# Message loop of a graph network: rows turned half a group ahead, one product block per half, first gathers moved into the degree stage

### Which function is being tuned?

```python
h = relu(layernorm(x))                                  # 12500 x 32
m = concatenate([h[src], edge_attr], axis=1)            # 200000 x 48
m = maximum(m @ w1a + b1a, 0.0)                         # 200000 x 96
m = m @ w1b + b1b
s = segment_sum(m, dst, num_segments=12500)
# a small network of [h, s / count] per node gives the new x
# then, ten times, with h2 = relu(layernorm(x)):
#   f = 0.9 * segment_sum((f * src_norm)[src], dst) * dst_norm + 0.1 * h2
```

### Which lines change?

The rows' tile and its semaphores are made before the degree stage (sorted_degrees), which now stands behind the layer norm and the store of the row table; the gathers of the first two groups are issued there, and GpSimd's loop begins with group 2. The indices of a group are copied two groups ahead, before the third quarter of the one-hots. TensorE turns rows by halves of a group: the first half of the next group in the middle of a group, the second at its beginning, behind the first half's product; there is one product block (8 columns) for each half. The one-hots have four buffers in place of two, and the run additions go with the second and third quarter of the one-hots in place of the first and second. The last two groups stand outside TensorE's loop. Two tiles of a later stage are laid over tiles of the edges.

```diff
+class Rows:
+    def __init__(self, nc, ctx, tag):
+        self.rows = ctx.enter_context(nc.sbuf_tensor(f"rows_{tag}", [P, SLOTS, G, 64], FP32))
+        self.gathered = [ctx.enter_context(nc.semaphore(f"gathered{s}_{tag}")) for s in range(SLOTS)]
+    def gather(self, pool, b, s, idx, columns):
+        for c in columns:
+            pool.indirect_dma_start(out=self.rows[:, s, c, 0:DN], out_offset=None, in_=b.dram.table,
+                                    in_offset=bass.IndirectOffsetOnAxis(ap=idx[:, c:c + 1], axis=0)).then_inc(self.gathered[s], 16)
...
+            for s in range(SLOTS):
+                ahead.gather(pool, b, s, edges.src[:, s * G:(s + 1) * G], range(G))
...
+    Q, H = 4, 2
+    HC, QW = G // H, WG // Q
+    HQ = Q // H
...
-        part_hot = sb("window_src_hot", [P, 2, P, QW], BF16)
+        part_hot = sb("window_src_hot", [P, Q, P, QW], BF16)
         iota_by_windows = sb("iota_by_windows", [P, P, QW], BF16)
-        place_hot = sb("window_place_hot", [P, 2, QW, WC], BF16)
+        place_hot = sb("window_place_hot", [P, Q, QW, WC], BF16)
...
             fetch_keys(0)
-            with pool.Fori(0, n_loops) as i:
+            pool.wait_ge(keys_turned, 1)
+            pool.sem_inc(taken, 1)
+            fetch_keys(1)
+            with pool.Fori(1, n_loops) as i:
                 for s in range(SLOTS):
                     g = i * SLOTS + s
-                    pool.wait_ge(turned, (g + 1) * Q)
+                    pool.wait_ge(turned, (g + 1) * H)
                     pool.sem_inc(taken, 1)
+                    pool.wait_ge(indexed, g - 1)
+                    pool.sem_inc(taken, 1)
+                    ahead.gather(pool, b, s, idx[:, s, :], range(G))
                     if s == 1:
                         pool.wait_ge(keys_turned, i + 1)
                         pool.sem_inc(taken, 1)
                         fetch_keys(i + 1)
-                    pool.wait_ge(indexed, g + 1)
-                    pool.sem_inc(taken, 1)
-                    for c in range(G):
-                        pool.indirect_dma_start(out=rows[:, s, c, 0:DN], out_offset=None, in_=b.dram.table,
-                                                in_offset=bass.IndirectOffsetOnAxis(ap=idx[:, s, c:c + 1], axis=0)) \
-                            .then_inc(gathered[s], 16)
...
-            nc.vector.tensor_copy(idx[:, 0, :], edges.src[:, 0:G]).then_inc(indexed, 1)
...
-                    nc.vector.tensor_copy(idx[:, 1 - s, :], edges.src[:, bass.ds((g + 1) * G, G)]).then_inc(indexed, 1)
...
+                        if q == HQ:
+                            nc.vector.tensor_copy(idx[:, s, :], edges.src[:, bass.ds((g + SLOTS) * G, G)]).then_inc(indexed, 1)
+                        nc.vector.tensor_tensor(part_hot[:, q, :, :], iota_by_windows[:, :, :],
                                                 keys[:, s * WG + q * QW:s * WG + (q + 1) * QW].unsqueeze(1).broadcast_to([P, P, QW]), ALU.is_equal)
                         for w in range(QW):
                             k = s * WG + q * QW + w
-                            nc.vector.tensor_scalar(place_hot[:, q % 2, w, :], iota_w[:, :], local[:, k:k + 1],
+                            nc.vector.tensor_scalar(place_hot[:, q, w, :], iota_w[:, :], local[:, k:k + 1],
                                                     weight[:, k:k + 1], ALU.is_equal, ALU.mult).then_inc(hot, 1)
-                            if q * QW + w < G:
-                                add_run(1 - s, g, q * QW + w)
+                            if 0 <= q * QW + w - QW < G:
+                                add_run(1 - s, g, q * QW + w - QW)
...
+            def keep_turned(g, half):
+                act.wait_ge(turned, SLOTS * H + g * H + (half + 1))
+                nc.scalar.copy(turn[:, half % H, :], b.banks[:, T_BANK, 0:HC // 2 * P]).then_inc(turn_read, 1)
+            keep_turned(0, 0)
...
-                    keep_turned(0)
                     act.wait_ge(sums_out[s], (i + 1) * 16)
                     act.sem_inc(passed, 1)
                     relu_messages(0)
+                    keep_turned(g, 1)
                     act.wait_ge(counts_out[s], (i + 1) * 16)
                     act.sem_inc(passed, 1)
                     for u in range(READS):
+                        if u == READS // H:
+                            relu_messages(1)
+                            keep_turned(g, H)
                         read_counts(u)
-                        q, at = divmod(u, QW // 4)
-                        if q < Q - 1 and at == 0:
-                            keep_turned(q + 1)
-                        if q < Q - 1 and at == 1:
-                            relu_messages(q + 1)
...
+            def turn_rows(s, half):
+                for k in range(HC // 2):
+                    c = half * HC + 2 * k
+                    last = nc.tensor.transpose(b.banks[:, T_BANK, k * P:(k + 1) * P],
+                                               rows[:, s, c:c + 2, :].rearrange("p c d -> p (c d)"), b.ident[:, :])
+                last.then_inc(turned, 1)
+            pe.wait_ge(gathered[0], G * 16)
+            pe.wait_ge(attrs_in[0], 16)
+            turn_rows(0, 0)
...
+                def mix(half):
+                    pe.wait_ge(turn_read, g * H + (half + 2))
+                    pe.wait_ge(mix_read, g * H + (half + 1))
+                    if half == 0 and s == 0:
+                        pe.wait_ge(local_made, i * KEY_STEPS + 4)
+                    if half == 0 and s == SLOTS - 1:
+                        pe.wait_ge(keys_in, (i + 2) * 16)
+                        turn_keys()
+                    for k in range(HC):
+                        at = 64 * (k % 2)
+                        last = nc.tensor.matmul(b.banks[:, M_BANK + k % 2, k // 2 * DH:(k // 2 + 1) * DH],
+                                                turn[at:at + DI + 1, half, (k // 2) * P:(k // 2 + 1) * P],
+                                                b.w1a[at:at + DI + 1, :], start=True, stop=True)
+                        if k >= HC - 2:
+                            last.then_inc(mixed, 1)
+                mix(0)
+                turn_rows(s, 1)
+                for r in range(WG // 2):
+                    if r == WG // 4:
+                        mix(1)
+                    if r == WG // 4 and not last_group:
+                        pe.wait_ge(gathered[1 - s], (i + 1 + s) * (G * 16))
+                        pe.wait_ge(attrs_in[1 - s], (i + 1 + s) * 16)
+                        turn_rows(1 - s, 0)
+                    count(r)
+            with pe.Fori(0, n_loops - 1) as i:
                 for s in range(SLOTS):
...
-                    turn_rows(0)
-                    mix(0)
-                    for r in range(WG // 2):
-                        count(r)
-                        q, at = divmod(r, QW // 2)
-                        if q < Q - 1 and at == 1:
-                            turn_rows(q + 1)
-                        if q < Q - 1 and at == 2:
-                            mix(q + 1)
+                    group(i, s, False)
+            for s in range(SLOTS):
+                group(n_loops - 1, s, s == SLOTS - 1)
+            pe.sem_inc(turned, 1)
...
-            sorted_degrees(nc, b, edges, overfull)
             layer_norm_relu(nc, b, "in")
             store_table(nc, b, b.h)
+            ahead = Rows(nc, edge_ctx, "fast")
+            sorted_degrees(nc, b, edges, overfull, ahead)
             prepare_sorted(nc, b, edges, ins, (same, cont, last_row, window_row, unsorted, overfull))
-            messages_and_counts(nc, b, edges, same, window_row, tail, counted_edges, crowded)
+            messages_and_counts(nc, b, edges, same, window_row, tail, counted_edges, crowded, ahead)
```

More of the change, by code:

```diff
@@ L119, in __init__ @@
         sb = lambda name, shape, dt=FP32: ctx.enter_context(nc.sbuf_tensor(f"{name}_{tag}", shape, dt))
-        self.src = sb("src_ends", [P, T + G], I32)
+        self.src = sb("src_ends", [P, TD], I32)
         self.dst = sb("dst_ends", [P, T], I32)
@@ L335, in _, with sorted_degrees @@
             last.then_inc(summed, 1)
-def sorted_degrees(nc, b, edges, overfull):
+def sorted_degrees(nc, b, edges, overfull, ahead):
     PIECES, ROUNDS, TOP = 4, 4, 8
@@ L907, in messages_and_counts @@
         sb = lambda name, shape, dt=FP32: ctx.enter_context(nc.sbuf_tensor(f"{name}_{b.tag}", shape, dt))
-        gathered = [sem(f"gathered{s}") for s in range(SLOTS)]
+        rows, gathered = ahead.rows, ahead.gathered
         attrs_in = [sem(f"attrs_in{s}") for s in range(SLOTS)]
@@ L921, in messages_and_counts @@
         idx = sb("idx", [P, SLOTS, G], I32)
-        rows = sb("rows", [P, SLOTS, G, 64])
-        turn = sb("turn", [P, 2, 2 * P])
+        turn = sb("turn", [P, H, HC // 2 * P])
         sums = sb("run_sums", [P, SLOTS, G, DH])
@@ L1002, in _ @@
                     g = i * SLOTS + s
-                    sp.wait_ge(turned, (g + 1) * Q)
+                    sp.wait_ge(turned, (g + 1) * H)
                     sp.sem_inc(passed, 1)
```

(45 more changed lines are left out.)

11 lines of the change are left out of this document (4 added, 7 removed).

### What did one profiled run look like?

One profiled execution on the slowest core, in us unless ns is written; L12 is line 12 of the kernel. 1 busy time (PEld: TensorE's weight loads), 2 busy tenths in 40 slices (PEclk: granted clock), 3 DMA queues, 4 the chain that ended last, 5 costly groups with the idle time before them and its releaser, 6 DMA issues. The chain is left out here.

```text
span 6466.4 us, 211281 instructions
## 1 busy us (share of the span) xinstructions
PE 5333.0 (82%) x85008; PEld 3482.0 (54%) x85008; DVE 4268.5 (66%) x12554; ACT 714.9 (11%) x1731; POOL 1690.4 (26%) x1738
## 2 busy tenths in 40 slices
PE   1465565565665567999999999999999999999998
PEld 1454555454555554655656556565655656556564
DVE  7677777777777766666666666666666666666665
ACT  0233333333333300000000000000000000000000
POOL 0677777777777660000000000000000000000000
PEclk9877777777777778999999999999999999999999
DMA  4333333333333315555555555555555555555555
GB/s 120 94 94 98 94 94 98 94 94 98 94 94 98 91 35 189 184 205 191 203 200 187 204 190 201 200 191 196 196 203 200 188 203 191 194 207 191 200 191 171
DMA packets 442565, 1013.53 MB, mean 157 GB/s; under 512 B 253146, under 2 KB 371898, under 8 KB 387322
## 3 DMA queue, kind: packets, MB, share of 16 engines
q1 hardware_dynamic: 386938, 968.76, 42.6%
q0 software_dynamic: 54912, 33.89, 3.2%
HBM read 838.71 MB, written 176.58 MB: 157 GB/s over the span
## 5 line engine op out<-in xcount | busy, mean ns | idle before, releaser
L1679 PE MATMUL banks_fast<-count_units_fast,feature_parts_fast 128*32 128x512 fp8e3 x70608 | 3824.1, 379 | 47.2 <-DVE count_units_fast L1574 46.6
L1679 PEld LDWEIGHTS banks_fast<-count_units_fast,feature_parts_fast 128*32 128x32 bf16 x70608 | 2182.9, 97 | 1665.4 <-issue 51.9
L1573 DVE TENSOR_SCALAR count_units_fast<-packed_ring_fast 128x512 int32<-128x512 int32 x2949 | 1257.8, 427 | 1423.0 <-PE banks_fast L1679 1382.0
L979 POOL DMA_INDIRECT rows_fast<-row_table,idx_fast x1568 | 1524.6, 972 | 480.2 <-issue 461.2
L1574 DVE TENSOR_SCALAR count_units_fast<-packed_ring_fast 128x512 int32<-128x512 int32 x2949 | 1240.7, 421 | 0.0
L1088 DVE TENSOR_SCALAR window_place_hot_fast<-iota_wide_fast,local_keys_fast,target_weight_fast 128x196 bf16<-128x196 f16 x3136 | 942.8, 345 | 0.0
L1221 PE MATMUL banks_fast<-identity_fast,rows_fast 128*128 128x128 f32 x784 | 203.7, 352 | 727.7 <-DMA rows_fast<-row_table,idx_fast 727.7
L1204 PE MATMUL banks_fast<-window_place_hot_fast,window_src_hot_fast 128*128 128x196 bf16 x3136 | 613.1, 282 | 0.0
L1084 DVE TENSOR_TENSOR window_src_hot_fast<-iota_by_windows_fast,window_keys_fast 128x1024 bf16<-128x1024 bf16 x392 | 271.0, 691 | 502.2 <-PE banks_fast L1210 490.2
L1210 PE MATMUL banks_fast<-window_place_hot_fast,window_src_hot_fast 128*128 128x196 bf16 x3136 | 590.2, 275 | 0.0
L1221 PEld LDWEIGHTS banks_fast<-identity_fast,rows_fast 128*128 128x128 f32 x784 | 111.6, 179 | 745.6 <-DMA rows_fast<-row_table,idx_fast 402.8
(11 more groups left out here) (277 smaller groups left out, 1335.1 us busy)
## 6 DMA issues: line engine op xcount, KB each, us to landing
packed_ring_fast<-edge_counts SPq DMA_DIRECT2D x422, 1792.0 KB, 7.5
edge_counts<-count_stage_fast SPq DMA_DIRECT2D x100, 784.0 KB, 3.9
running_sums<-run_sums_fast SPq DMA_DIRECT2D x100, 768.0 KB
rows_fast<-row_table,idx_fast POOLq DMA_INDIRECT x1568
rows_fast<-attrs_padded SPq DMA_DIRECT2D x98, 128.0 KB
attrs_padded<-in_edge_attr SPq DMA_DIRECT2D x1, 12500.0 KB, 41.1
row_table<-h_nodes_fast SPq DMA_DIRECT2D x1, 1568.0 KB, 5.2
edge_keys<-keys_fast SPq DMA_DIRECT2D x1, 1568.0 KB, 5.1
```

The lines of the kernel that those rows point to most:

```text
L979: pool.indirect_dma_start(out=rows[:, s, c, 0:DN], out_offset=None, in_=b.dram.table, in_offset=bass.IndirectOffsetOnAxis(ap=idx[:, s, c:c ...
L1573: nc.vector.tensor_scalar(to[..., 0:P // 8], of, NIBBLES, None, ALU.bitwise_and)
L1679: last = nc.tensor.matmul(b.banks[at:at + DN, SWEEP[m % 2], 0:COLS], parts[:, side, j, k * DN:(k + 1) * DN], of_strip.bitcast(FP8), start= ...
```

### What were the times without the change?

| | |
|---|---|
| time, median of 3 | 6470.43 us (6469.07 to 6472.3) |
| profiled execution, its own time | 6468.25 us |
| its span | 6466.4 us |
| mean granted clock of TensorE | 0.915 of full speed |
| TensorE busy | 5333.0 us (82%) |
| VectorE busy | 4268.5 us (66%) |
| GpSimd busy | 1690.4 us (26%) |
| ScalarE busy | 714.9 us (11%) |
| L979, the row gathers, GpSimd | 1568 instructions, 1524.6 us busy, mean 972 ns, 480.2 us idle before them |
| L1204 and L1210, the counting matmuls, TensorE | 613.1 us and 590.2 us |
| L1088, one-hots, VectorE | 942.8 us |

### What was predicted before the run?

The prediction took GpSimd's row gathers to bound the message loop: 41 us gained by moving 32 gathers, less 8 at the start and 6 at the end, gave 27 us less, 6443 us, range 6424 to 6463.

### Faster or slower?

The kernel needs nearly the same time, 0.14% more.

Over 40 runs each the changed kernel took 6478.71 us (6473.54 to 6484.62) and the kernel before 6469.79 us: a ratio of 1.0014, with a 95% interval of 1.0009 to 1.0019. It is 9 us slower. The profiled execution has a span of 6476.2 us.

The account below looks back on a forecast made before the run.

Parts of the forecast that it names:

- GpSimd sets the pace in the message loop: Message loop: GpSimd issues row gathers at 21.0 us a group; VectorE and TensorE wait, so shortening their work is off the limit.
- 32 gathers at 1.27 us are 41 us off the loop: Message loop: the first 32 of 1568 gathers move into GpSimd's idle time in the degree stage, taking 41 us off.
- 8 us are given back at the start: Loop start: group 2's gathers wait for an index copy behind two quarters of group 0's one-hots, estimated at 8 us.
- the degree stage may stretch a few us: Degree stage, which receives the first 32 gathers: may lengthen by a few us, left to the range and not in the sum.
- 6 us are given back at the end: Loop end: when the last rows land TensorE still owes eight counting steps, 5 us, with the second product block 6 us.
- The forecast 27 us: Whole kernel: 41 us gained less 8 at the loop's start and 6 at its end, 27 us less, giving 6443 us.
- the chance of 0.10 for slower: Whole kernel: slower had 0.10, beside 0.82 for faster by over 0.2% and 0.08 for within 0.2%.
- The strongest way to the other side: Message loop: slots freed later than 12 us after rows land could stall GpSimd 0.5 us in 96 groups, adding 48 us: 6491.

### Why was the prediction wrong?

The forecast was 6443 us, 27 us faster than before; measured were 6478.71 us, 9 us slower.

The main cause of the outcome is the place of the propagation loop in TensorE's instruction stream. The new message code (two groups written out behind its loop) puts 440 more instructions of TensorE ahead of it. The traces' records give this count: 49 passes of 495 instructions and 23 outside them before, 48 passes of 488 and 470 outside them after, a product of a turned half by w1a, both fp32, being two matmuls with two weight loads (L1251: 3136 and 3136 for 1568 products). That moved the untouched propagation loop to a place at which the stream of instructions breaks: 35 matmuls behind each of its four back edges TensorE stood about 3.1 us with nothing to wait for, then ran 3 to 4 us at a granted clock of 0.50, 5.5 us a time, 22 us in all, and the blocks with the head sweeps of every second step were 1.4 to 2.5 us longer, 9 us. The propagation took 33 us more. With 140 increments of an unused semaphore ahead of it, which only move the loop, the changed kernel took 6444.92 us, ratio 0.9957 to the kernel before (at that place the propagation even takes 6.0 us less than in the kernel before); with 256 of them the breaks were back and it took 6498.16 us, 18 us of that for the increments themselves; and the kernel before, its loop moved by 184, which is 440 less 256, broke off as well and took 6509.82 us where it takes 6470.56, 7 us of that for the increments. In these last two runs the first and the third back edge showed the changed kernel's break behind 35 matmuls, 2.8 to 3.4 us, and the second and the fourth a longer one before the first matmul, 5.2 to 5.4 us. That the place of the loop makes the loss is shown by these runs; that what is missing is the next piece of the program is read from the packets that bring it: in each of the 16 breaks at the back edges of four traces the sweep goes on 1.3 to 1.9 us after such a packet ends.

Point by point:

- That GpSimd sets the pace in the message loop, at 21.0 us a group, and that what shortens TensorE's or VectorE's work is off the path: right. A group takes 21.1 us after; TensorE's wait for rows only moved and grew (from 6.3 us to 9 or 10 us). With the first 32 gathers put back in the loop and all the rest of the change kept (and the padding), the kernel took 28.7 us more and was level with the kernel before, ratio 1.000 (0.999 to 1.0009). In that run 9.7 us were lost at the front and 4.0 won by the place of the propagation loop, so that turning ahead, the larger product blocks and the four buffers bought 2.5 us up to the node stage, no more than its start moves between executions.
- That 32 gathers at 1.27 us are 41 us off the loop: right; from the loop's first gather to the end of its last the kernel before takes 2064.6 us (176.83 to 2241.47), the changed one 2022.7 (195.80 to 2218.49), 41.9 less.
- That 8 us are given back at the start, by the index copy behind two quarters of one-hots: nearly right; the loop's first gather came 19.0 us later, of which 9.2 us belong to this stage.
- That the degree stage may stretch a few us, which was left to the range: the size was too small. The next stage began 9.8 us later, most likely because the row table's store, moved to stand beside the copy of the edge attributes, took 14.7 us to land in place of 5.2. The gathers in the degree stage had no part in it; without them that stage began just as late (142.49 us).
- That 6 us are given back at the end, since TensorE still owes half a group: wrong, though harmless; from the end of the last row gather to the node stage it is 29.6 us against 30.3 before.
- The sum to the node stage: 41.9 - 9.2 - 9.8 + 0.7 = 23.6 us, and the traces show 23.7. The forecast 27 us were right within 4, in part by luck: 9.8 us had been left out at the front and 6.7 too many taken off at the end.
- The step that failed is the one left unsaid: that stages which the diff doesn't touch keep their time. The sum ended at the loop's end, and its 27 us were taken off the whole kernel's time, with nothing for the propagation, which took 33 us more. The range of 6424 to 6463 us had no room for it, and the chance of 0.10 for slower was put on another stage.
- The strongest way to the other side was sought in the wrong stage. The slot is free 8.2 us after the rows land (12 us had been reckoned), and GpSimd hardly waited for it: of its 92.3 us idle in 400 us, 90.5 were its own issue gap.

What stays open: why some places run clean, and why at one and the same place against the pieces the changed kernel has one kind of break, and the kernel before moved by 184 and the changed one moved by 256 have two. At the breaks behind 35 matmuls a packet of instructions ends 0.9 to 1.4 us before the end of the fold (the eight matmuls ahead of the back edge) and the next begins 3.5 to 3.8 us behind it; where TensorE stood before the first matmul there is none in the last 4 us before the fold's end, and the next begins 2.4 to 2.6 us behind it. With the next packet at the same time of 2.3 to 2.6 us, the kernel before moved by 116 broke off for 1.1 us behind 68 matmuls. By such a rule the changed kernel moved by 60 should have broken off within the first ten matmuls; it didn't, and nor does the kernel before, a few places from there. The traces show when the pieces are carried, not what asks for them. The head sweeps were not tested apart either; they went with the place of the loop in every run. The 9.8 us of the front, put down to the store and the copy of the attributes side by side, were read from the traces and not tested alone.

### What carries over to other kernels?

When a change to one stage moves the total by tens of us in an unexpected direction, compare the untouched stages first, interval by interval: a regular event of another engine (here a copy for every block) makes the few long blocks stand out. The time of TensorE's long loop, 30,825 instructions by the same count, depended here on how many instructions stand ahead of it: 440 more, from the last two groups written out, cost the propagation 33 us, and 60 harmless instructions in a spot where the engine waits anyway took the kernel from 6478.71 us to 6448.00 in a single run. One such run shows whether an edit upstream did the same. And what is worth moving off a path is the work of the engine that sets the pace: 32 of its instructions moved to an idle stretch gave the gain, and a whole restructuring of the others gave none that stands out from the spread between executions.

### What did the runs show of the hardware?

- By the place of the propagation loop in TensorE's instruction stream, TensorE broke off at the loop's back edges or ran on, with "issue" as the only mark. With the loop 184 places (modulo 256, from where the kernel before has it) further on, the break was 2.82 to 3.39 us long behind 35 matmuls (all four back edges of the changed kernel, the first and the third of the kernel before moved by 184 and of the changed one moved by 256), or 5.16 to 5.37 us before the first matmul (the second and the fourth of these two). At 116 (the kernel before moved by 116) it was 0.71 to 1.14 us behind 68 matmuls. At 0 (the kernel before), 68 (the changed kernel with 140, with and without the gathers in the loop) and 244 (the changed kernel with 60) TensorE stood at most 0.3 us between two of the first 200 matmuls. The four profiled executions with breaks there had one at each of their four back edges. From 116 to 184 the break moved by 33 matmuls, each with its weight load, for 68 instructions; padding by 256 brought it back, 3.09 us behind 35 matmuls. The loop is built with hint_back_edge=True in all eight kernels (L1724 of the changed one), so also in the four that broke off.
- The packets that bring instructions had 16,384 bytes each, 611 of them behind 2400 us in the changed kernel and 608 in the kernel before, for five passes of a loop of 30,825 instructions. In the 16 breaks at the back edges of four traces TensorE went on 1.3 to 1.9 us after such a packet had ended. Two of the changed kernel's breaks in head sweeps (until 3443.07 and 3841.03) lie 15,360 instructions apart, 60 times 256.
- The product of a turned half by w1a, both fp32, is two matmuls with two weight loads for each of its 8 columns (L1251 of the changed kernel, 1509.77 us: 16 and 16), while its four turns, fp32 as well, are 4 and 4 (L1208, 1510.83 us); counting the products once led to a wrong forecast in one run.
- Increments of a semaphore on TensorE came 0.15 us apart in all the runs that have them (60 to 256 of them). 184 put the first copy of the sums 7.1 us late, 256 put it 17.8 us late; the last of 140 began at 2439.48 us, 1.6 us before the first matmul of the stage (2441.07), inside TensorE's wait for VectorE.
- Behind the changed kernel's breaks of 2.8 to 3.4 us in a stretch at full clock, TensorE's granted clock stood at 0.50 for 3 to 4 us, and each made its block 5.4 to 5.8 us longer. At the third back edge of the kernel before moved by 184 and of the changed one moved by 256, breaks of 2.82 and 3.06 us left the clock at 1.00 and cost 3.9 and 4.1 us. Behind the breaks of 5.2 to 5.4 us it stood at 0.50 for 4 to 6 us and they cost over 7 us (blocks of 72.0 to 72.6 us in place of 64.9); the breaks of 0.7 to 1.1 us in the kernel before moved by 116 left it at 1.00.
- The same store of 1568 KB took 5.2 us to land in the kernel before, issued at 127.24 us, and 14.7 us in the changed kernel, issued at 62.48 us, beside a copy of 12.5 MB from DRAM to DRAM (issued at 32 us, 41 us to landing in both).
